# Low parts on GpSimd, a scan for expert places, and integer slots in a routed audio tower

### Which function is being tuned?

```python
# B = 64 sequences, T = 14 tokens each: N = 896 rows of d = 128; E = 10, K = 2, 512 hidden
rc = gelu(conv1d_same(xt, rc_w1, rc_b1))           # exact gelu, 3 taps
logits = transpose(conv1d_same(rc, rc_w2, rc_b2)).reshape(-1, E)
vals, idx = top_k(logits, K)
gv = softmax(vals)
h = elu(einsum('nd,edh->enh', x2, e_w1) + e_b1)
eo = einsum('enh,ehd->end', h, e_w2) + e_b2
y = einsum('end,ne->nd', eo, gates)                # two experts a row
sh = conv1d_same(silu(conv1d_same(xt, sh_w1, sh_b1)), sh_w2, sh_b2)   # 9 taps, 512 hidden; 1 tap
z = x + y + transpose(sh)
out = layernorm(z) * ln_g + ln_b                   # added to the layer's input
```

### Which lines change?

- The subtraction for the low parts of the third range of rows (`M_ORDER[2]`, used by m = 0 and 3) and that for the low part of the second combined weight (m = 2) are issued by GpSimd, after its first weight and ahead of the scatter. They stood on VectorE, behind the slots and ahead of the owners.
- The first place of each expert was a product with a triangle of ones and a sum; it is now a running sum (a scan) less the expert's own blocks. The triangle is no longer loaded.
- The slots are written as whole numbers by the sum itself; a conversion was a separate instruction.
- The owners follow the slots at once, and their own addition goes, since the scan has its result.
- Semaphores for each head are merged into counters, with waits on their counts.

```diff
@@ sync @@
-            for dst, src in ((cols_s, cols), (tri_s, tri), (upper_s, upper)):
+            for dst, src in ((cols_s, cols), (upper_s, upper)):
@@ gpsimd @@
-                pool.wait_ge(S(f"exp{hd}"), 1)
+                pool.wait_ge(S("exp_done"), hd + 1)
...
             pool.wait_ge(S("wu_h_done"), 3)
             pool.tensor_tensor(wu12_l[:, 0], wu12[:, 0], wu_h[:, 1], ALU.subtract).then_inc(S("wu1_l"), 1)
+            pool.wait_ge(S("wu_h_done"), 4)
+            pool.tensor_tensor(wu12_l[:, 1], wu12[:, 1], wu_h[:, 2], ALU.subtract).then_inc(S("wu2_l"), 1)
+            pool.wait_ge(S("dsf_form"), 3)
+            pool.wait_ge(S("dsf_h"), 3)
+            sl = dsf_range(M_ORDER[2])
+            pool.tensor_tensor(dsf_l[:, sl], dsf[:, sl], dsf_h[:, sl], ALU.subtract).then_inc(S("dsf_l_rows"), 1)
             pool.wait_ge(S("xs_zero"), 32)
@@ tensor @@
-                pe.wait_ge(S("dsf_l"), {1: 1, 2: 2}.get(m, 3))
+                if m in (0, 3):
+                    pe.wait_ge(S("dsf_l_rows"), 1)
+                else:
+                    pe.wait_ge(S("dsf_l"), m)
                 product(c, m, 1, last)
@@ vector @@
             dve.wait_ge(S("count_mm"), 1)
+            dve.wait_ge(S("pool_cst"), 4)
...
             link(V.tensor_reduce(nblk[:], over[:], AX.X, ALU.add))
-            link(V.tensor_tensor(ahead[:], tri_s[:], nblk[:].rearrange("p (o f) -> p o f", o=1).broadcast_to([P, E, E]), ALU.mult))
-            link(V.tensor_reduce(bst[:], ahead[:], AX.X, ALU.add))
+            link(V.tensor_tensor_scan(bend[:], nblk[:], zero_s[:, 0:E], 0.0, ALU.add, ALU.add))
+            link(V.tensor_tensor(bst[:], bend[:], nblk[:], ALU.subtract))
...
-            link(V.tensor_reduce(slot_f[:], placed[:].rearrange("p k i e -> p (k i) e"), AX.X, ALU.add))
-            V.tensor_copy(slot[:], slot_f[:]).then_inc(S("slot_done"), 1)
-            low_part(2)
-            dve.wait_ge(S("wu_h_done"), 4)
-            V.tensor_tensor(wu12_l[:, 1], wu12[:, 1], wu_h[:, 2], ALU.subtract).then_inc(S("wu2_l"), 1)
-            link(V.tensor_tensor(bend[0:1], bst[0:1], nblk[0:1], ALU.add))
+            with nc.allow_low_precision(reason="whole numbers"):
+                V.tensor_reduce(slot[:], placed[:].rearrange("p k i e -> p (k i) e"), AX.X, ALU.add).then_inc(S("slot_done"), 1)
             link(V.tensor_tensor(past[:], bend[0:1].rearrange("p (o e) -> p o e", o=1).broadcast_to([1, NB, E]),
...
                 dve.wait_ge(S("a2_done"), c + 1)
+                if c == 0:
+                    dve.wait_ge(S("dsf_l_rows"), 1)
```

More of the change, by code:

```diff
@@ L119, in conv_pieces, with build @@
     return out
-def build(nc, xT, wtok, wqkvo, wrc1, wrc2, wsh1, wsh2, wexp, b2sh, cols, rows, brow, ident, tri, upper, spare_ids, out):
+def build(nc, xT, wtok, wqkvo, wrc1, wrc2, wsh1, wsh2, wexp, b2sh, cols, rows, brow, ident, upper, spare_ids, out):
     with ExitStack() as ctx:
@@ L160, in build @@
         spare_id = sb("spare_id", [P, NB, XW - D])
-        tri_s = sb("tri_s", [P, E, E])
         tsh = raw[:, 0:HC * N].rearrange("p (c n) -> p c n", c=HC)
@@ L236, in build @@
         nblk = sb("nblk", [P, E])
-        ahead = sb("ahead", [P, E, E])
         bst = sb("bst", [P, E])
@@ L241, in build @@
         placed = sb("placed", [P, TOP, NT, E])
-        slot_f = sb("slot_f", [P, TOP * NT])
         slot = sb("slot", [P, TOP * NT], I32)
@@ L469, in _ @@
                     add_weights(1)
-                pool.wait_ge(S(f"exp{hd}"), 1)
+                pool.wait_ge(S("exp_done"), hd + 1)
                 pool.wait_ge(S("v_done"), 2 * (hd // 2) + 2)
                 product_pv(pool, hd).then_inc(S(f"pv{hd}"), 1)
-            pool.wait_ge(S("ld_cst"), 16 * 4)
+            pool.wait_ge(S("ld_cst"), 16 * 3)
             pool.wait_ge(S("tok_mm"), len(GROUPS))
@@ L646, in _ @@
             contexts(0)
-            pe.wait_ge(S("sub1"), 1)
+            pe.wait_ge(S("sub_done"), 2)
             contexts(3)
@@ L652, in residual @@
                 mm(ps[bank][:, 0:len(tiles) * D], ident_s[:], src[:, tiles[0]:tiles[-1] + 1, :], start=True, stop=False)
-            pe.wait_ge(S("sub2"), 1)
-            pe.wait_ge(S("inv3"), 1)
+            pe.wait_ge(S("sub_done"), 3)
+            pe.wait_ge(S("inv_done"), 4)
             def context_transposes(k):
@@ L975, in exps @@
             def exps(hd):
-                act.wait_ge(S(f"sub{hd}"), 1)
+                act.wait_ge(S("sub_done"), hd + 1)
                 A(weight(hd), sd[:, hd, :].rearrange("p (r s) -> p r s", s=T), ACT.Exp, scale=float(DH) ** -0.5)\
-                    .then_inc(S(f"exp{hd}"), 1)
+                    .then_inc(S("exp_done"), 1)
             exps(0)
-            act.wait_ge(S("ld_cst"), 16 * 4)
+            act.wait_ge(S("ld_cst"), 16 * 3)
             A(hcol[:], cols_s[:, C_SH1:C_SH1 + HC], ACT.Copy, scale=0.5).then_inc(S("hcol_done"), 1)
@@ L1193, in softmax_in @@
                                 smx[:, h, :].rearrange("p (r o) -> p r o", o=1).broadcast_to([P, T, T]),
-                                ALU.subtract).then_inc(S(f"sub{h}"), 1)
+                                ALU.subtract).then_inc(S("sub_done"), 1)
             def denominator(h):
-                dve.wait_ge(S(f"exp{h}"), 1)
+                dve.wait_ge(S("exp_done"), h + 1)
                 link(V.tensor_reduce(sden[:, h, :], weight(h), AX.X, ALU.add))
-                V.reciprocal(sden[:, h, :], sden[:, h, :]).then_inc(S(f"inv{h}"), 1)
+                V.reciprocal(sden[:, h, :], sden[:, h, :]).then_inc(S("inv_done"), 1)
             def context(h):
-                dve.wait_ge(S(f"inv{h}"), 1)
+                dve.wait_ge(S("inv_done"), h + 1)
                 V.tensor_tensor(head(ctx_s[:], h), context_sum(h).rearrange("p (r e) -> p r e", e=DH),
@@ L1240, in _ @@
             dve.wait_ge(S("v_done"), 4)
-            dve.wait_ge(S("exp3"), 1)
+            dve.wait_ge(S("exp_done"), 4)
             product_pv(V, 3).then_inc(S("pv3"), 1)
@@ L1247, in _ @@
                 context(hd)
-            dve.wait_ge(S("sub0"), 1)
+            dve.wait_ge(S("sub_done"), 1)
             sum_inner(2)
@@ L1458, in shape_constants @@
 def shape_constants():
-    tri = np.ascontiguousarray(np.broadcast_to(np.tril(np.ones((E, E), np.float32), -1), (P, E, E)))
-    return np.eye(P, dtype=np.float32), tri, np.triu(np.ones((P, P), np.float32), 1)
+    return np.eye(P, dtype=np.float32), np.triu(np.ones((P, P), np.float32), 1)
 def shape_numbers():
@@ L1503 @@
                             f("e_b1").reshape(E, HC, P).transpose(0, 2, 1)], axis=2)
-    ident, tri, upper = shape_constants()
+    ident, upper = shape_constants()
     chunks = a["x"].reshape(B, LX * FEATS)[:, :JX * P].reshape(B, JX // 2, 2, P).transpose(3, 2, 1, 0)
@@ L1520 @@
         "brow": brow,
-        "ident": ident, "tri": tri, "upper": upper,
+        "ident": ident, "upper": upper,
         "spare_ids": spare_numbers(),
```

### What did one profiled run look like?

How to read it: one execution, slowest core, us unless ns; L and a number is a source line. 1 busy time by engine, 2 the same in 40 slices (tenths; PEclk the granted TensorE clock), 3 DMA queues, 4 the chain that set the end, 5 groups by cost and what they waited for, 6 DMA issues and landing times.

```text
span 161.5 us, 3076 instructions
## 1 busy us (share of the span) xinstructions
PE 152.1 (94%) x1015; PEld 134.5 (83%) x1015; DVE 129.0 (80%) x349; ACT 78.3 (48%) x195; POOL 87.1 (54%) x77
## 2 busy tenths in 40 slices
PE   7899899999999999999999998999999999999870
PEld 2597689899985658889899987999999999989730
DVE  0158999979998999879977765999999999892582
ACT  2124848201025779952034314677777777831040
POOL 1073699999999684002777720056454455541050
PEclk9999999999999999999999999999999999999996
DMA  5999999985960000000199129999899994002603
GB/s 153 290 387 412 267 186 277 211 102 90 178 122 2 0 0 6 0 0 0 50 256 363 56 52 284 380 401 354 281 351 281 334 309 161 32 32 32 216 0 114
DMA packets 19697, 28.35 MB, mean 176 GB/s; under 512 B 4982, under 2 KB 14337, under 8 KB 19682
## 3 DMA queue, kind: packets, MB, share of 16 engines
q1 hardware_dynamic: 17062, 21.47, 43.9%
q0 software_dynamic: 1696, 5.52, 14.4%
q10 hardware_dynamic: 924, 1.17, 2.6%
HBM read 19.73 MB, written 5.28 MB: 155 GB/s over the span
## 4 chain that ended last, share of the span: by engine, by line
PE 59%; DMA 12%; DVE 11%; POOL 9%; issue 4%; ACT 2%; SPq 1%; DVEq 0%; POOLq 0%
PE psum L627 13%; PE psum L756 13%; PE psum L744 12%; POOL xs_rows L499 8%; PE psum L558 5%; DMA xT_s<-xT 4%; PE psum L716 3%; PE psum L535 3%; DMA wring<-ys_rows 3%; PE psum L552 2%; DMA ys_rows<-yb,xid 2%; DVE stats L1145 2%; PE psum L731 2%; DMA xs_rows<-xT_s,slot 2%; DMA xb<-xs_rows 1%
## 5 line engine op out<-in xcount | busy, mean ns | idle before, releaser
L509 POOL DMA_INDIRECT ys_rows<-yb,xid x22 | 21.6, 980 | 25.9 <-ACT yb L1102 18.2
L1092 ACT ACTIVATE wu<-psum,wring 128x128 f32<-128x128 f32 x92 | 26.1, 372 | 9.5 <-PE psum L744 9.5
L1412 DVE SCALAR_TENSOR_TENSOR tb<-psum,wring,wu 128x128 f32<-128x128 f32 x92 | 25.9, 344 | 0.8
L756 PE MATMUL psum<-wring,tb 128*128 128x128 f32 x184 | 24.8, 278 | 0.1
L744 PE MATMUL psum<-xTb,wring 128*128 128x128 f32 x184 | 24.3, 275 | 0.0
L499 POOL DMA_INDIRECT xs_rows<-xT_s,slot x14 | 14.1, 1010 | 17.6 <-DVE slot L1343 13.6
L756 PEld LDWEIGHTS psum<-wring,tb 128*128 128x128 f32 x184 | 22.3, 191 | 0.6 <-DVE tb L1412 0.3
L744 PEld LDWEIGHTS psum<-xTb,wring 128*128 128x128 f32 x184 | 22.4, 192 | 0.5 <-issue 0.5
L627 PE MATMUL psum<-prod,ident_s 128*128 128x196 f32 (+1 forms) x120 | 21.6, 341 | 0.0
L627 PEld LDWEIGHTS psum<-prod,ident_s 128*128 128x128 f32 x120 | 21.1, 190 | 0.0
L360 POOL TENSOR_TENSOR prod<-es,vt 128x3136 f32<-128x3136 f32 x3 | 19.2, 6456 | 0.0
(11 more groups left out here) (183 smaller groups left out, 275.6 us busy)
## 6 DMA issues: line engine op xcount, KB each, us to landing
wring<-wexp SPq DMA_DIRECT2D x23, 514.0 KB, 5.0
wu<-raw POOLq DMA_DIRECT2D x2, 1536.0 KB, 12.0
raw<-wsh SPq DMA_DIRECT2D x2, 768.0 KB, 9.1
xs_rows<-zero_s SPq DMA_DIRECT2D x1, 1472.0 KB, 16.2
ys_rows<-zero_s SPq DMA_DIRECT2D x1, 896.0 KB, 21.5
xT_s<-xT SPq DMA_DIRECT2D x2, 384.0 KB, 5.9
wu<-wsh SPq DMA_DIRECT2D x1, 768.0 KB, 7.5
xb<-xs_rows SPq DMA_DIRECT2D x1, 585.0 KB, 5.9
```

Source lines behind the costliest of these rows:

```text
L509: pool.indirect_dma_start(ys_dram, bass.IndirectOffsetOnAxis(ap=xid[:, j:j + 1], axis=0), yb[:, j % NY, :], None)\
L756: ins = mm(ps[Y_BANK][:, 0:D], tb[:, j % NTT, c, :], wring[:, j % NR, W2 + c * P:W2 + (c + 1) * P], start=(c == 0), stop=(c == HC - 1))
L1092: ins = A(eb[:, j % NEB, c, :], ps[U_BANKS[j % NU]][:, c * P:(c + 1) * P], ACT.Exp, bias=wring[:, j % NR, B1 + c:B1 + c + 1])
L1412: ins = V.scalar_tensor_tensor(tb[:, j % NTT, c, :], ps[U_BANKS[j % NU]][:, c * P:(c + 1) * P], wring[:, j % NR, B1 + c:B1 + c + 1], eb[:, ...
```

### How long did it take before?

| | |
|---|---|
| time, median of 3 | 161.89 us (161.72 to 162.87) |
| the profiled execution | 163.29 us, span 161.5 us |
| PE busy | 152.1 us (94%) |
| DVE busy | 129.0 us (80%) |
| POOL busy | 87.1 us (54%) |
| ACT busy | 78.3 us (48%) |
| POOL xs_rows L499 in the chain that ended last | 8.2% |
| PE psum L716 in that chain | 3.0% |

### What was expected?

The prediction took TensorE as nearly always busy at the routing, its 0.49 us idle before the gathered blocks capping any gain; slots some 0.36 us earlier gave 161.89 - 0.36, so 161.5 us, range 160.9 to 162.4.

### Faster or slower?

The edit cost 4.2% of the run time.

| | before | changed |
|---|---|---|
| time, median of 10 | 162.7 us (161.72 to 163.41) | 169.6 us (167.87 to 171.1) |
| the profiled execution | 163.29 us, span 161.5 us | 167.78 us, span 166.0 us |

The ratio is 1.0415, with a 95% interval of 1.0371 to 1.0459: the changed kernel is 4% slower. The profiled execution of the changed kernel is one of its faster ones; the spans of most others lie between 167 and 168.5 us, at a mean clock (granted to TensorE, 1.00 is full speed) of 0.965 to 0.968 instead of its 0.974.

What follows compares the result with a forecast made beforehand.

Steps and rivals of the forecast that it cites:

- The step that failed: Before the scatter: two subtractions moved from VectorE to GpSimd, idle 13.60 us, cost 3.5 and 2.3 us there, delaying nothing.
- The prediction's strongest case against itself: At 62 to 70 us, moved work slows VectorE 30% on some 6 us: 163.3 us; slower by over 1%: 0.06.
- The terms for VectorE's short steps: In the routing: scan and subtraction save 0.15 us with gaps, the dropped conversion 0.21 us; slots some 0.36 us earlier.
- the whole sum of the prediction: For the whole kernel: 161.89 us less the 0.36 us by which the slots come earlier, so 161.5 us.
- The scan and the subtraction of ten numbers: VectorE's steps for the expert places: estimated at 0.20 and 0.16 us, in place of 0.27 and 0.26 us.
- The subtractions and the first two scatters: On GpSimd: if VectorE's large subtractions lengthened these scatters, 0.5 us more would come, beyond what TensorE can use.

### Why was the prediction wrong?

**The main cause of the loss** is the subtraction for the second weight's low part, 1536 columns, moved from VectorE to GpSimd. There it runs beside VectorE's forming of `dsf`, the sums and differences of rows for the shared convolution. Both read two operands from SBUF, the memory of the tiles, and they took turns by whole instructions: the second forming took 4.45 us instead of about 1.15 us, and TensorE waited 3.42 us for the low rows instead of 0.20 us. Moved alone into the kernel before, this subtraction made it 1.0455 of before (1.0394 to 1.0515), as slow as the whole change (1.0415); with it alone put back, the changed kernel was at 1.0162. The Trainium skill, in SBUF — State Buffer, section Who interferes with whom, says it as a rule: "A DVE instruction with two SBUF inputs contends with a GpSimd instruction that reads SBUF, not with one that only writes it". The traces agree on both halves: 4.45 us beside a subtraction, 1.29 us at most beside a fill of 4112 columns that took GpSimd 3.55 us. A VectorE reduction with one SBUF operand was not held either: in the attention of the kernel before, one of 3.43 us began 0.96 us after a GpSimd product of two SBUF tiles and ended 1.51 us before it.

**The step that failed: the moved subtractions were taken to be off the path, because GpSimd was free there.** The prediction put the cost of the two moved subtractions at nothing, because GpSimd was idle for 13.60 us ahead of the scatter, which is true; they took 4.41 and 2.38 us there in the changed kernel (3.5 and 2.3 forecast). That TensorE had not waited for them while they stood on VectorE is true as well. But the question was whether VectorE would do work with two SBUF operands meanwhile, and between 62 and 68 us it did nothing else, on the path to TensorE's next product. The prediction's strongest case against itself did name the slowing of VectorE between 62 and 70 us, but priced it as 30% of 6 us, 1.8 us, for 163.3 us, and gave a slowdown of over 1% a chance of 0.06; measured were 169.6 us. It is not a percentage: the instruction that comes second waits for the end of the one that it meets. The second forming lost 3.3 us at one meeting, and with the weight's subtraction back on VectorE an addition of 70 columns in the routing went from 0.23 to 1.63 us beside the subtraction for the rows.

**What the wait set off was not in the sum at all.** In the changed kernel's profile, TensorE was idle 3.42 us, and its clock then fell from 2.4 to 1.2 GHz, from about 68.7 to 75.5 us; that brought another 2.96 us up to the products that count the rows of each expert. The 18 products for the logits took 3.82 us instead of 2.09 us. Filling the wait with idle products, with VectorE as late as in the changed kernel, brought the ratio from 1.0415 to 1.0243, so about 2.8 us of the 6.8 us lost (1.4 to 4.2 us by the two intervals) are the half clock that followed the wait. Some is left in that run, from about 70.8 to 74.1 us. The Trainium skill, in TensorE: Matmul & The Clock Gate, section What's actually happening, says that the clock is set by how busy the array has been; the dip behind the idle stretch agrees. In the run with the filled wait, and in another one told below, the clock also fell while TensorE counted as busy, and no run here shows why.

**The second move costs too, and the two losses do not add.** With the weight's subtraction back on VectorE and the one for the third range of rows still on GpSimd, the kernel stood at 1.0162 of before, about 2.6 us; with both back, at 0.9985 (0.9948 to 1.0022). So the subtraction for the rows costs 2.6 us there. The addition that it held for 1.4 us is an early step of the routing; TensorE then waited 1.44 us for the choice of experts and 1.46 us for the first gathered rows (none and 0.49 us before). In the changed kernel itself this collision did not occur: TensorE's slow products made VectorE wait until 72.49 us for the logits, and GpSimd was done with the rows at 72.67 us, before the first routing step with two SBUF operands at 72.90 us. With the wait filled the logits came at 70.84 us, and the same addition took 1.62 us again, though TensorE, at half clock, did not wait for it.

**The terms for VectorE's short steps were right in size.** That the slots come 0.36 us sooner was the whole sum of the prediction; 0.39 us was measured with both subtractions left on VectorE. The scan and the subtraction of ten numbers took 0.18 and 0.17 us (0.20 and 0.16 forecast). That TensorE could use at most 0.49 us of it, its wait for the first gathered rows, agrees: this wait fell to 0.15 us. The time of that kernel is 0.15% under before with an interval that holds zero, so that the 0.36 us reach the end was not shown.

**The subtractions and the first two scatters.** The prediction left open whether VectorE's large subtractions made GpSimd's first two scatters 1.23 us long, where later ones took 0.96 us. The traces say that they did, and by the same turns. Before, the subtraction for the rows ended on VectorE at 76.05 us and the scatter issued during it at 77.04 us, 0.99 us later; with both subtractions back in the changed kernel the two ends were 74.90 and 75.89 us. With only the weight's longer subtraction behind the slots, the first scatter took 1.77 us: the ends were 76.79 and 77.79 us. The second scatters of 1.23 us ended 0.87 us after the subtraction that they met. In the changed kernel, with no subtraction there, the first two took 1.16 us (beside a short product with two SBUF operands) and 0.99 us. That gain could not matter, since TensorE was the later one by then.

### What carries over to other kernels?

Before work is moved to an idle GpSimd, list what VectorE does in that stretch. What reads PSUM alone went on beside it (0.38 us for the reduction of the logits, beside a subtraction), and so did a reduction with one SBUF operand (3.43 us, beside a product); an operation with two SBUF operands waited for the end of GpSimd's instruction, so a short one on the path can lose nearly the length of a long one off it. It works the other way too: GpSimd's scatter waited for VectorE's subtraction. A wait of some microseconds on TensorE must be priced with the half clock that can follow: 2.96 us in the profile here, behind a wait of 3.42 us. Where GpSimd only wrote, VectorE was not held.

### What did the runs show of the hardware that was not expected?

Half clock also came without a long wait. In the profiled execution of the kernel in which GpSimd filled 4112 columns with zeros in place of the weight's subtraction, TensorE had idled only 0.24 us ahead of the products with low rows. It then ran these and the 18 products of 30 columns (2.09 us) without a gap and at full clock, and yet the clock was at half speed from about 68.3 to 71.7 us:

```profile
66.00:68.00 2.00, 2.00 (x20) 2.00 (x19) 1.50 (x2) 1.99 (x3) 0.42 (x1) 1.00 0.00 0
68.00:70.00 2.00, 2.00 (x9) 1.89 (x9) 1.92 (x2) 1.97 (x4) 1.99 (x1) 0.58 0.00 0
70.00:72.00 2.00, 2.00 (x8) 1.94 (x7) 1.72 (x9) 0.32 (x1) 0.00 (x0) 0.56 0.00 0
```

The run with the filled wait shows the same behind the same 18 products (from about 70.8 to 74.1 us). The profiles of the kernel before, of the one with the weight's subtraction put back and of the one with both put back have the same 18 products, and the clock stood at 1.00 throughout from 60 to 80 us. TensorE counts as busy at this place in all of them. So both falls came behind the small products, which ran without a fall in three other profiles; no run here took them away, and the cause stays open.
